# A gated layer, a median mask and a linear layer: down behind gate and up by two tiles instead of one, the linear layer by three instead of two

**Profile.** The page is one execution under the profiler, slowest core; times in us unless marked ns, Lnnn a source line. Parts: engine busy times, 40 slices in busy tenths (PEclk is TensorE's granted clock), DMA queues, the critical chain, the costliest instruction groups (busy, mean ns, idle before and its releaser), DMA issues.

```text
span 497.9 us, 7168 instructions
## 1 busy us (share of the span) xinstructions
PE 464.0 (93%) x2272; PEld 384.2 (77%) x2272; DVE 362.4 (73%) x893; ACT 273.9 (55%) x377; POOL 109.7 (22%) x164
## 2 busy tenths in 40 slices
PE   7985495999999999999999999999999999999784
PEld 5874384888888888888888888888888888887563
DVE  6749678585968778685868778685868677676863
ACT  5786463737466473837466473737366573767200
POOL 1048305021222212021212222021212222010032
PEclk9999597999999999999999999999999999999998
DMA  8940000010100101010100101010100101010011
GB/s 344 392 157 5 16 2 0 1 64 2 64 2 21 44 0 63 0 63 0 63 0 21 42 0 63 0 63 0 63 0 21 42 0 44 1 43 1 1 43 42
DMA packets 10229, 22.34 MB, mean 45 GB/s; under 512 B 1152, under 2 KB 1152, under 8 KB 10208
## 3 DMA queue, kind: packets, MB, share of 16 engines
q1 hardware_dynamic: 10208, 22.10, 12.4%
HBM read 17.90 MB, written 4.19 MB: 44 GB/s over the span
## 4 chain that ended last, share of the span: by engine, by line
PE 61%; issue 20%; POOL 7%; DVE 5%; ACT 4%; POOLq 2%; DVEq 1%
PE ps_up L818 6%; PE ps_up L819 6%; PE ps_up L821 6%; PE ps_gate L818 5%; PE ps_gate L819 5%; PE ps_gate L821 5%; PE ps_down L818 5%; PE ps_down L819 5%; PE ps_down L821 5%; ACT signs L414 3%; PE ps_gate L943 3%; PE ps_lin L821 2%; PE ps_lin L819 2%; PE ps_lin L818 2%; POOLq L313 2%
## 5 line engine op out<-in xcount | busy, mean ns | idle before, releaser
L414 ACT ACTIVATE signs<-mag,thr 128x1383 int8<-128x1383 f32 x112 | 162.6, 1452 | 74.5 <-DVE thr L614 41.5
L818 PE MATMUL ps_up<-up_hi,xT_hi 128*128 128x512 f32 (+1 forms) x192 | 74.3, 387 | 0.0
L818 PE MATMUL ps_gate<-gate_hi,xT_hi 128*128 128x512 f32 (+1 forms) x192 | 71.1, 370 | 1.5 <-DVE xT_lo L518 1.5
L437 ACT ACTIVATE gated<-ps_gate 128x1376 f32<-128x1376 f32 x16 | 21.1, 1321 | 93.4 <-PE ps_gate L821 93.4
L819 PE MATMUL ps_up<-up_lo,xT_hi 128*128 128x512 f32 (+1 forms) x192 | 71.4, 373 | 0.0
L819 PE MATMUL ps_gate<-gate_lo,xT_hi 128*128 128x512 f32 (+1 forms) x192 | 70.6, 369 | 0.0
L818 PE MATMUL ps_down<-down_hi,mT_hi 128*128 128x512 f32 (+1 forms) x165 | 66.1, 401 | 0.9 <-DVE mT_lo L518 0.8
L819 PE MATMUL ps_down<-down_lo,mT_hi 128*128 128x512 f32 (+1 forms) x165 | 65.6, 398 | 0.0
L821 PE MATMUL ps_down<-down_hi,mT_lo 128*128 128x512 f32 (+1 forms) x165 | 65.5, 397 | 0.0
L610 DVE TENSOR_SCALAR moves<-signed 128x1 int32<-128x1 f32 x96 | 20.4, 213 | 43.5 <-ACT signs L414 42.7
L821 PE MATMUL ps_up<-up_hi,xT_lo 128*128 128x512 f32 (+1 forms) x192 | 50.1, 369 | 0.0
(11 more groups left out here) (105 smaller groups left out, 831.1 us busy)
## 6 DMA issues: line engine op xcount, KB each, us to landing
x_in<-x_dram SPq DMA_DIRECT2D x16, 256.0 KB, 2.7
x_res<-x_dram SPq DMA_DIRECT2D x16, 256.0 KB, 2.6
out_dram<-x_res SPq DMA_DIRECT2D x16, 256.0 KB, 2.0
weights_low<-w_gate_t_dram SPq DMA_DIRECT2D x4, 688.0 KB, 6.0
weights_low<-w_up_t_dram SPq DMA_DIRECT2D x4, 688.0 KB, 11.0
weights_low<-w_down_t_dram SPq DMA_DIRECT2D x5, 512.0 KB, 14.9
weights_low<-w_lin_t_dram SPq DMA_DIRECT2D x1, 1024.0 KB, 12.4
weights_low<-w_down_t_dram SPq DMA_DIRECT2D x1, 192.0 KB, 12.7
```

Source lines behind the costliest of these rows:

```text
L414: nc.scalar.activation(signs[:, :], mag[:, b, 0:INNER + PADS], ACT.Sign, bias=thr[:, :], scale=-1.0, accum_out=signed[:, :]).then_inc(coun ...
L437: nc.scalar.activation(gated[:, b, :], ps_gate[:, 0:INNER], ACT.Silu).then_inc(silu_ready, 1)
L818: nc.tensor.matmul(dst, lhs_hi, rhs_hi, start=first, stop=False)
```

**Timings so far.**

| | before |
|---|---|
| median of 3 runs | 499.37 us (499.21 to 499.6) |
| span of the profiled execution | 497.9 us |
| TensorE busy | 464.0 us, 93% |
| VectorE busy | 362.4 us, 73% |
| ScalarE busy | 273.9 us, 55% |
| GpSimd busy | 109.7 us, 22% |
| 0 to 40 us: TensorE busy, granted clock | 35.85 us, 1.00 |
| 40 to 70 us | 17.85 us, 0.77 |
| 70 to 100 us | 23.83 us, 0.89 |
| 300 to 440 us | 140.00 us, 1.00 |
| 480 to 498 us | 10.06 us, 0.92 |

**Task.**

```python
x = L0_attn_x                                   # 2048 x 512, f32
h = layernorm(x)
s = silu(h @ w_gate.T)                          # 2048 x 1376
_, idx = top_k(-abs(s), 688)                    # the 688 smallest of each row
s[rows, idx] = 0.0
x = x + layernorm((s * (h @ w_up.T)) @ w_down.T)
w = weight * weight_scale                       # 512 x 512, one scale for each 128 x 128 block
out = x + layernorm(layernorm(x) @ w.T)
```

**Patch.** Down of a tile now stands two iterations behind its gate and up, and the linear layer three. The product overwrites the gated tile, which has three buffers instead of two; the mask is applied to it in place, and the two weights' scaling and low parts move from GpSimd to VectorE, in smaller pieces. The first seven tiles and the last one have orders of their own on every engine, and the middle ones one common order, all unrolled. Gate and up of tiles 0, 1 and 2 are issued ahead of the first down product, and in the last tile the down products of tiles 13, 14 and 15 and the linear layers of 12 to 15 follow the last up. The flag matmul takes bf16 and stands in other places, residual loads and PSUM banks are placed to match, and the matmuls that nobody reads are 28 at the start and none at the end (37 and 27 before). The diff, cut to its core (TILES is 16):

```diff
-        masked = sb("masked", [P, INNER], F32)
-        gated = sb("gated", [P, 2, INNER], F32)
+        gated = sb("gated", [P, 3, INNER], F32)
+        scratch = sb("scratch", [P, INNER], F32)
...
-            def down_low(blocks):
-                for c in blocks:
-                    rows = min(P, INNER - c * P)
-                    pool.wait_ge(down_hi_ready, c + 1)
-                    low_part(down_lo[0:rows, c, :], down_raw[0:rows, c, :],
-                             down_hi[0:rows, c, :]).then_inc(down_lo_ready, 1)
-
-            def scale_lin():
-
-                pool.wait_ge(lin_loaded, 32)
-                lin_blocks = lin_raw.rearrange("p c (o n) -> p (c o) n", n=P)
-                nc.gpsimd.tensor_tensor(lin_blocks, lin_blocks,
-                                        lin_scale[:, :].unsqueeze(2).to_broadcast([P, KC * KC, P]),
-                                        ALU.mult).then_inc(lin_scaled, 1)
-
-            def lin_low():
-                pool.wait_ge(lin_hi_ready, KC)
-                low_part(lin_lo[:, :, :], lin_raw, lin_hi[:, :, :]).then_inc(lin_lo_ready, 1)
-
-            each_iteration(pool, iteration)
...
+            silu(0)
+            magnitude(0)
+            up_high(3)
+            count(0, 0)
+            xT_high(1)
+            count(0, 1)
+            down_high(0)
+            count(0, 2)
+            down_high(1)
+            count(0, 3)
+            count(0, 4)
+            down_high(2)
+            count(0, 5)
+            xT_high(2)
+            silu(1)
+            magnitude(1)
+            down_high(3)
+            count(0, 6)
+            down_high(4)
+            down_high(5)
+            down_high(6)
+            count(1, 0)
+            down_high(7)
+            count(1, 1)
+            count(1, 2)
+            down_high(8)
...
+            def down_low(c):
+                rows = min(P, INNER - c * P)
+                dve.wait_ge(down_hi_ready, c + 1)
+                low_part(down_lo[0:rows, c, :], down_raw[0:rows, c, :],
+                         down_hi[0:rows, c, :]).then_inc(down_lo_ready, 1)
+
+            def scale_lin(c):
+                if c == 0:
+                    dve.wait_ge(lin_loaded, 32)
+                blocks = lin_raw[:, c, :].rearrange("p (o n) -> p o n", n=P)
+                V.tensor_tensor(blocks, blocks,
+                                lin_scale[:, c * KC:(c + 1) * KC].unsqueeze(2).to_broadcast([P, KC, P]),
+                                ALU.mult).then_inc(lin_scaled, 1)
+
+            def lin_low(c):
+                dve.wait_ge(lin_hi_ready, c + 1)
+                low_part(lin_lo[:, c, :], lin_raw[:, c, :], lin_hi[:, c, :]).then_inc(lin_lo_ready, 1)
+
...
+            def keep(n):
+                kept = gated[:, n % 3, :]
+                V.scalar_tensor_tensor(kept, mag[:, n % 2, 0:INNER], drop_at[:, :], kept,
+                                       ALU.is_gt, ALU.mult).then_inc(masked_ready, 1)
+
+            def make_product(n):
+                dve.wait_ge(mag_ready, n + 1)
+                dve.wait_ge(up_done, n + 1)
+                V.tensor_tensor(gated[:, n % 3, :], gated[:, n % 3, :], ps_up[:, 0:INNER],
+                                ALU.mult).then_inc(product_ready, 1)
+
...
+            start_threshold(1)
+            make_product(1)
+            move_threshold(1, 0)
+            hand_over(0)
+            down_low(2)
+            move_threshold(1, 1)
+            x_hat(3)
+            scale_lin(1)
+            down_low(3)
+            scale_lin(2)
+            down_low(4)
+            move_threshold(1, 2)
+            keep(0)
+            down_low(5)
+            down_low(6)
+            move_threshold(1, 3)
+            mT_low(0, 0)
+            down_low(7)
+            mT_low(0, 1)
+            move_threshold(1, 4)
+            down_low(8)
+            down_low(9)
+            xT_low(3)
+            move_threshold(1, 5)
+            mT_low(0, 2)
+            largest_below(1)
...
+            for i in range(7, TILES - 1):
+                linear_stats(i - 4)
+                settle(i - 1)
+                down_stats(i - 3)
+                linear_norm(i - 4)
+                start_threshold(i)
+                first_residual(i - 3)
+                middle_stats(i - 3)
+                move_threshold(i, 0)
+                mT_low(i - 2, 0)
+                mT_low(i - 2, 1)
+                move_threshold(i, 1)
+                second_norm(i - 3)
+                make_product(i)
+                move_threshold(i, 2)
+                if i + 2 < TILES:
+                    stats_in(i + 2)
+                mT_low(i - 2, 2)
+                if i + 2 < TILES:
+                    x_hat(i + 2)
+                move_threshold(i, 3)
+                x2T_low(i - 3)
+                xT_low(i + 1)
+                hand_over(i - 1)
+                move_threshold(i, 4)
+                keep(i - 1)
+                move_threshold(i, 5)
+                largest_below(i)
+
...
-            keep_clock(15)
-            keep_clock(22)
...
-                if has(-2) and has(0):
-                    linear()
-                if has(-1):
-
-                    if has(1):
-                        pe.wait_ge(xT_lo_ready, i + 2)
-                    elif not is_tail(i):
-                        pe.wait_ge(down_read, i - 1)
...
+            keep_clock(20)
+            pe.wait_ge(ident_ready, 1)
+            xT(0)
+            keep_clock(8)
+            gate(0, 0)
+            gate(0, 1)
+            gate(0, 2)
+            gate(0, 3)
+            up(0, 0)
+            up(0, 1)
+            up(0, 2)
+            xT(1)
+            up(0, 3)
+            pe.wait_ge(silu_ready, 1)
+            gate(1, 0)
+            gate(1, 1)
+            gate(1, 2)
+            gate(1, 3)
+            xT(2)
+            pe.wait_ge(product_ready, 1)
+            up(1, 0)
+            up(1, 1)
+            up(1, 2)
+            up(1, 3)
+            pe.wait_ge(silu_ready, 2)
+            gate(2, 0)
+            gate(2, 1)
+            flag(0)
+            gate(2, 2)
+            gate(2, 3)
+            pe.wait_ge(product_ready, 2)
+            up(2, 0)
+            up(2, 1)
+            up(2, 2)
+            pe.wait_ge(silu_ready, 3)
+            mT(0, 0)
+            mT(0, 1)
+            mT(0, 2)
+            up(2, 3)
+            xT(3)
+            pe.wait_ge(xT_lo_ready, 4)
+            down(0, 0)
+            down(0, 1)
+            down(0, 2)
+            pe.wait_ge(flag_read, 1)
+            flag(1)
+            gate(3, 0)
+            gate(3, 1)
+            gate(3, 2)
+            gate(3, 3)
+            pe.wait_ge(product_ready, 3)
+            up(3, 0)
+            up(3, 1)
+            pe.wait_ge(silu_ready, 4)
+            mT(1, 0)
+            mT(1, 1)
+            up(3, 2)
+            mT(1, 2)
+            up(3, 3)
+            pe.wait_ge(flag_read, 2)
+            x2T(0)
+            pe.wait_ge(down_read, 1)
+            down(1, 0)
+            down(1, 1)
+            pe.wait_ge(product_ready, 4)
+            flag(2)
+            pe.wait_ge(x2T_lo_ready, 1)
+            xT(4)
+            down(1, 2)
...
+            for i in range(7, TILES - 1):
+                gate(i, 0)
+                gate(i, 1)
+                gate(i, 2)
+                gate(i, 3)
+                pe.wait_ge(flag_read, i - 1)
+                up(i, 0)
+                up(i, 1)
+                pe.wait_ge(silu_ready, i + 1)
+                mT(i - 2, 0)
+                up(i, 2)
+                mT(i - 2, 1)
+                up(i, 3)
+                pe.wait_ge(down_read, i - 2)
+                down(i - 2, 0)
+                pe.wait_ge(lin_read, i - 3)
+                x2T(i - 3)
+                mT(i - 2, 2)
+                down(i - 2, 1)
+                pe.wait_ge(product_ready, i + 1)
+                flag(i - 1)
+                xT(i + 1)
+                down(i - 2, 2)
+                linear(i - 3)
+            gate(TILES - 1, 0)
+            gate(TILES - 1, 1)
+            gate(TILES - 1, 2)
+            gate(TILES - 1, 3)
+            pe.wait_ge(flag_read, TILES - 2)
+            up(TILES - 1, 0)
+            pe.wait_ge(lin_read, TILES - 4)
+            flag(TILES - 2)
+            pe.wait_ge(silu_ready, TILES)
+            mT(TILES - 3, 0)
+            mT(TILES - 3, 1)
+            up(TILES - 1, 1)
+            up(TILES - 1, 2)
+            up(TILES - 1, 3)
+            mT(TILES - 3, 2)
+            pe.wait_ge(down_read, TILES - 3)
+            down(TILES - 3, 0)
+            pe.wait_ge(flag_read, TILES - 1)
+            x2T(TILES - 4)
+            pe.wait_ge(product_ready, TILES)
+            mT(TILES - 2, 0)
+            down(TILES - 3, 1)
+            mT(TILES - 2, 1)
+            down(TILES - 3, 2)
+            down(TILES - 2, 0)
+            pe.wait_ge(x2T_lo_ready, TILES - 3)
+            flag(TILES - 1)
+            mT(TILES - 2, 2)
+            down(TILES - 2, 1)
+            mT(TILES - 1, 0)
+            mT(TILES - 1, 1)
+            down(TILES - 2, 2)
```

(428 more changed lines are left out.)

792 lines of the change are left out of this document (345 added, 447 removed).

**Effect.** Change in run time: -6.0%.

The changed kernel takes 469.49 us (469.23 to 470.86, 4 runs), the kernel before 499.49 us beside it. The ratio is 0.9397, 95% interval 0.9377 to 0.9417: 30 us faster. The profiled execution has a span of 467.4 us where it was 497.9.

What follows compares the result with a forecast made beforehand. The prediction took TensorE alone to bound the middle, busy 269.75 of 270 us, with gains only at the ends: 499.4 - 15 (start) - 6 (end) - 1 (fewer idle matmuls) = 477 us, 468 to 486 in 8 of 10 cases.

Steps and rivals of the forecast that it cites:

- the gain must come from the two ends: Whole kernel: the middle, bound by TensorE alone, gives almost nothing; the start gives 15 us and the end 6.
- the loss at 80 to 90 us: Start: this stretch holds 15 matmuls where the middle's pace gives 49.6; TensorE waits there for the first masked tile.
- the way to 505 us: Start, slower case: 19 pieces in VectorE's search, at most 28 us at 1.5 us each; slower had chance 0.05.
- The term of the start: Start: 15 us back by issuing gate and up of tile 2 during the mask wait; fewer idle matmuls may bring 1.
- 19.7 us lost: Start: stretches 40 to 50, 50 to 60 and 80 to 90 us fall 98 matmuls short of the middle's pace.
- about 5 us of new waits: Start, before down of tile 0: left as new waits because low parts move to VectorE, busy 9.58 of 10 us.
- I expect the middle to keep its pace: From 110 to 380 us: TensorE alone bounds the kernel at 4.96 matmuls a microsecond; the change takes almost nothing off.
- The term of the end: End: 6 us back, with 2 kept for the last norm; what follows the last matmul stays.
- the two reasons given: End: three down products and four linear layers after the last up cover the last search and most norms.

**Why the prediction was right, and where it was too high.**

The forecast was 477 us, from 468 to 486; the time is 469.5, faster as forecast and inside the range, 7.5 us under the point.

**Main cause: TensorE no longer stands idle for the first masked tile.** The forecast had said that the gain must come from the two ends, and that gate and up of tile 2 would be issued while the first mask is searched. That holds. In the kernel before, TensorE waited 4.3 us for the flag of the first search and 7.8 us for its mask, and then ran at a granted clock of 0.50; in the changed kernel it computes through that time. With one wait added to the changed kernel, so that gate of tile 2 is issued only once the first mask is there, it took 482.4 us: 13 of the 30 us are lost, with a wait of 9.8 us and a gate of tile 2 that took 2.8 us longer at the lower clock. With the weights' low parts back on GpSimd as well it took 486.4 us, 17 of the 30 lost. By the traces the middle and the end hold 5.1 and 4.9 us of the other 13; some 3 us of the start, where fewer matmuls that nobody reads stand ahead, were not taken apart.

The forecast put the loss at 80 to 90 us down to the first mask too. That was wrong: TensorE waited there 6.2 us for the second norm of tile 0, an instruction of VectorE that took 4.71 us beside a low part of 4.50 us on GpSimd and takes 0.55 elsewhere. The wait is gone in the changed kernel. It stays away with the low parts back on GpSimd in small pieces, and it falls to 2.8 us with the low parts moved and the order as it was; what removed it was not tried further.

**Moving the weights' low parts from GpSimd to VectorE is a lesser cause, and overlaps with the first.** The forecast feared this as the way to 505 us, since 19 pieces would stand in VectorE's search. They did not delay the first mask, which came at 53.2 us where it was usable at 56.2 before. The work on GpSimd had cost VectorE more: an instruction on 128x6 elements that takes 0.22 us took 4.79 beside GpSimd's scaling. On VectorE a piece took about 0.6 us, not the 1.5 that GpSimd's rows had given as the bound. Done alone in the kernel before, the move gained 4.7 us (494.4 us). Undone in the changed kernel it cost 1.3 us (470.8 us), hardly more than the runs spread, and with gate of tile 2 held as well 4.0 us (486.4 against 482.4 us): the work of tile 2 covers most of what the move saves.

**The term of the start was 4 us too small.** The forecast took 15 us back at the start and 1 from fewer idle matmuls; by the marks in the two timelines it is 20.2 in all, of which 1.7 are there when gate of tile 1 starts. The step that was mis-sized is "19.7 us lost": it counts three stretches of 10 us. From 20 to 110 us the kernel before holds 325 matmuls where the pace of the middle gives 446, a loss of 24.5 us. The "about 5 us of new waits" were right: the changed kernel holds 420, a loss of 5.3 us, 4.4 of it waits.

**The step that failed is "I expect the middle to keep its pace".** A busy share of 269.75 of 270 us was read as a bound that nothing here could move. But busy does not say that the matmuls lie as close as they can: a tile fell from 27.9 to 27.4 us with the same products, 5.1 us from tile 4 to tile 15. With the flag matmul (the small one that sums over the rows whether a search failed) put back to f32 the changed kernel needs 27.60 us a tile, so 0.22 us comes from that detail, which the forecast passed over. The turn of the loop made up 0.1 by the timelines alone; the cause of the other 0.2 is open.

**The term of the end was nearly right, its cause in part.** 6 us were forecast and 4.9 found; the 6.15 us after the last matmul stayed, as forecast. Of the two reasons given, that the last search is covered and that linear layers fill the last norms, the second brought most: 3.3 us of matmuls that nobody reads are gone, while TensorE's waits fell only from 5.0 to 4.2 us, since the kernel before covered the last search in part too. That the later down products are needed for it now is shown: with the first blocks of the down product of tile 14 held until tile 15 was masked, the kernel took 477.7 us.

In sum, 20.2 + 5.1 + 4.9 us of the span stand against 16 + 0 + 6 of the forecast.

**What to carry to other kernels.**

Where a pipeline starts with a long chain between other engines, count what the bounding engine could do without the chain's result; a later stage that runs one tile further behind buys that work, here at no cost in the steady state (27.4 us a tile after 27.9), and at the end leaves work to fill the last waits. Price a wait of TensorE with what the clock takes after it. And before a stage that is 100% busy is called fixed, compare the distance of like instructions in two iterations with the sum of its parts: small instructions between the large ones can cost more than their own time, as the flag did here.

**What the runs showed of the hardware.**

- A wait of TensorE can cost more than itself. After 9.8 us of waiting, the matmuls of gate ran at 0.43 us from start to start instead of 0.23 for some 6 us. Shorter waits did so at times: in the changed kernel the granted clock was 0.83 over 90 to 100 us, with only 32 matmuls done, after two waits of 1.17 and 0.50 us with transposes between them. After a wait of 2.0 us that ended at 60.55 us it stayed at 1.00; after the like wait in the kernel with the f32 flag it was 0.83 over 60 to 70 us.
- GpSimd's work held even VectorE's smallest instructions as long as its own ran: 0.22 us became 4.79, a 128x512 norm of 0.55 us took 4.71, and 128x1 and 128x8 instructions of 0.22 and 0.23 us took 1.13 to 1.29. VectorE's max over 1376 values (one input in SBUF) kept its 1.59 us beside a GpSimd instruction. The rule of the Trainium skill (SBUF — State Buffer, section Who interferes with whom) says that a VectorE instruction with at most one SBUF input outside the two-port modes does not contend with GpSimd, which agrees.
- A flag matmul of two columns, which the trace shows busy for 0.19 us in f32 and 0.18 in bf16, changed the period of a tile by 0.22 us: in f32 it is two instructions, after which the next matmul started 0.12 us later where the one takes 0.04, and the down matmuls ahead of it took 2.92 us where they take 2.85.
